# Expert stage of a gated cross-attention and mixture-of-experts block: one TensorE semaphore per step, down products two steps behind, one GpSimd clear behind each pair of result scatters

### What is the reference?

```python
x = x + tanh(g_xattn) * xattn(layernorm(x), ctx, mask, ...)
h0 = layernorm(x).reshape(-1, 256)
topk_idx, topk_w = router(h0, gate_w, e_bias)          # 6 of 32 experts for each token, weights sum to 2.5
combine = zeros(T, 32).at[arange(T)[:, None], topk_idx].add(topk_w)
h = relu(einsum('th,eih->tei', h0, up_w)) ** 2 * combine[:, :, None]      # 128 hidden values per expert
moe_out = einsum('tei,ehi->th', h, down_w)
shared = relu(h0 @ shared_up_w.T) ** 2 @ shared_down_w.T                  # 512 hidden values
x = x + tanh(g_ffn) * (moe_out + shared)
```

### What does the change do?

Three things are edited together, all in the expert stage.

1. **Signals of PE.** The semaphores `s_xtp`, `s_eup` and `s_edn` give way to one, `s_step`, that PE raises once at the end of each step, behind its last instruction. Waits for rows_t, up or down of a pair become waits for a step's end.
2. **Order.** A step p is now down(p-2), up(p), rows_t(p+2), so the down product of a pair comes one step later, and there is one step more. ACT's and DVE's `save_out` move with it (ACT now in even steps, DVE in odd ones), `pick_rows` moves from odd steps to the following even ones, and the part loads move by one step. down(p) now waits for both engines' saves of pair p - 2 by a semaphore.
3. **POOL.** `pause()` moves out of the inner loop: scatter, scatter, clear for every pair.

```diff
-PART_LOAD = {DONE[1] + 4 + 12 * t // 5: t for t in range(24)}
-PART_LOAD.update({DONE[6] + 4 + 2 * i: 24 + i for i in range(4)})
+PART_LOAD = {DONE[1] + 5 + 12 * t // 5: t for t in range(24)}
+PART_LOAD.update({DONE[6] + 5 + 2 * i: 24 + i for i in range(4)})
...
+ROWS_T, UP, DOWN = 1, 3, 5
...
                 if p >= 6:
-                    sp.wait_ge(s_xtp, p - 5)
+                    sp.wait_ge(s_step, ROWS_T + p - 6)
                     sp.wait_ge(s_pick, (p - 6) // 2 + 1)
...
                         bounds_check=bound, oob_is_err=False).then_inc(s_ys[p % 8], 16)
-                    pause()
+                pause()
...
             def save_rows_t(p):
-                act.wait_ge(s_xtp, p + 1)
+                act.wait_ge(s_step, ROWS_T + p)
...
-            for p in range(N_PAIRS + 1):
+            for p in range(N_PAIRS + 2):
                 if p + 2 < N_PAIRS:
                     save_rows_t(p + 2)
                     copy_up(p + 2)
-                if p % 2:
-                    save_out(p - 1)
+                if p >= 2 and p % 2 == 0:
+                    save_out(p - 2)
...
             def relu_square(p):
-                dve.wait_ge(s_eup, p + 1)
+                dve.wait_ge(s_step, UP + p)
...
-            pick_rows(0)
-            for p in range(N_PAIRS + 1):
+            for p in range(N_PAIRS + 2):
                 if p < N_PAIRS:
                     relu_square(p)
-                if p >= 2 and p % 2 == 0:
-                    save_out(p - 1)
-                if p % 2 and p + 1 < N_PAIRS:
-                    pick_rows((p + 1) // 2)
+                if p >= 3 and p % 2:
+                    save_out(p - 2)
+                if p % 2 == 0 and p < N_PAIRS:
+                    pick_rows(p // 2)
...
                 if p < 2:
                     pe.wait_ge(s_acc, 2 * GAP - 1 + p)
-                elif p % 2 == 0:
-                    pe.wait_ge(s_ey[0], p // 2)
+                else:
+                    pe.wait_ge(s_ey[p % 2], p // 2)
...
-            rows_t(0)
-            rows_t(1)
-            for p in range(N_PAIRS + 1):
+            rows_t(0).then_inc(s_step, 1)
+            rows_t(1).then_inc(s_step, 1)
+            for p in range(N_PAIRS + 2):
+                if p >= 2:
+                    last = expert_down(p - 2)
                 if p < N_PAIRS:
-                    expert_up(p)
+                    last = expert_up(p)
                 if p + 2 < N_PAIRS:
-                    rows_t(p + 2)
-                if p >= 1:
-                    expert_down(p - 1)
+                    last = rows_t(p + 2)
+                last.then_inc(s_step, 1)
```

More of the change, by code:

```diff
@@ L272, in flamingo_block @@
         s_ld = [sem(f"rows_loaded_{i}") for i in range(6)]
-        s_xtp = sem("rows_t_psum")
+        s_step = sem("expert_steps_done")
         s_xts = sem("rows_t")
-        s_eup = sem("expert_hidden_psum")
         s_ewu = sem("expert_up_weights_copied")
         s_eht = sem("expert_hidden_t")
-        s_edn = sem("expert_out_psum")
         s_ey = [sem(f"expert_out_by_{e}") for e in ("act", "dve")]
@@ L370, in _ @@
                     store(PART_LOAD[p - 13])
-            sp.wait_ge(s_edn, N_PAIRS)
+            sp.wait_ge(s_step, DOWN + N_PAIRS - 1)
             for i in range(N_LAST):
@@ L608, in save_out @@
             def save_out(p):
-                act.wait_ge(s_edn, p + 1)
+                act.wait_ge(s_step, DOWN + p)
                 act.wait_ge(s_pick, p // 2 + 1)
@@ L996, in save_out @@
             def save_out(p):
-                dve.wait_ge(s_edn, p + 1)
+                dve.wait_ge(s_step, DOWN + p)
                 if p == 7:
@@ L1033, in _ @@
                 for step in range(3):
-                    if p + 3 + step > N_PAIRS:
+                    if p + 3 + step > N_PAIRS + 1:
                         add_parts(t, step)
@@ L1356, in rows_t @@
                                                   ring[:, p % 6, j, c * P:(c + 1) * P], ident)
-                ins.then_inc(s_xtp, 1)
+                return ins
             def expert(p, j):
@@ L1369, in expert_up @@
                                 start=c == 0, stop=c == KC - 1, skip_group_check=True)
-                ins.then_inc(s_eup, 1)
+                return ins
             def expert_down(p):
@@ L1384, in expert_down @@
                             start=True, stop=True, skip_group_check=True)
-                ins.then_inc(s_edn, 1)
-            rows_t(0)
-            rows_t(1)
-            for p in range(N_PAIRS + 1):
+                return ins
+            rows_t(0).then_inc(s_step, 1)
[3 more added lines that the diff above has]
+                    last = expert_down(p - 2)
                 if p < N_PAIRS:
-                    expert_up(p)
+                    last = expert_up(p)
                 if p + 2 < N_PAIRS:
-                    rows_t(p + 2)
-                if p >= 1:
-                    expert_down(p - 1)
+                    last = rows_t(p + 2)
+                last.then_inc(s_step, 1)
                 if p in SHARED_STEP:
```

### Where does the old version spend its time?

One profiled execution on the slowest core, in us unless ns is written; L12 is line 12 of the kernel. 1 busy time (PEld: TensorE's weight loads), 2 busy tenths in 40 slices (PEclk: granted clock), 3 DMA queues, 4 the chain that ended last, 5 costly groups with the idle time before them and its releaser, 6 DMA issues.

```text
span 829.7 us, 17903 instructions
## 1 busy us (share of the span) xinstructions
PE 723.2 (87%) x5420; PEld 614.9 (74%) x5420; DVE 530.7 (64%) x1744; ACT 417.2 (50%) x1251; POOL 655.3 (79%) x903
## 2 busy tenths in 40 slices
PE   5979999989898989889989999999499889859875
PEld 4868888878787878766648889998388778738754
DVE  1765566878778686865541566664288777757662
ACT  1367566655565555535322677665376554626410
POOL 1254435798989898998888888888888888888883
PEclk9999999999998999989989999999699999988998
DMA  9900001332222222426468566665699998879644
GB/s 301 331 3 2 2 1 50 104 130 84 83 77 77 83 77 89 165 89 235 147 228 264 163 207 191 183 201 173 215 288 329 310 295 276 273 244 306 212 156 133
DMA packets 77662, 140.53 MB, mean 169 GB/s; under 512 B 13686, under 2 KB 60033, under 8 KB 77056
## 3 DMA queue, kind: packets, MB, share of 16 engines
q1 hardware_dynamic: 50896, 63.26, 25.3%
q0 software_dynamic: 19968, 52.34, 17.2%
q10 hardware_dynamic: 6704, 23.80, 9.2%
HBM read 73.80 MB, written 69.73 MB: 173 GB/s over the span
## 4 chain that ended last, share of the span: by engine, by line
POOL 47%; PE 22%; DVE 10%; issue 9%; DVEq 5%; DMA 3%; ACT 2%; ACTq 0%; POOLq 0%; SPq 0%
POOL token_parts L452 24%; POOL bias_o L423 13%; POOL routed_rows L429 10%; PE ps L1179 4%; PE ps L1168 4%; PE ps L1070 3%; PE ps L1155 2%; PE ps L1120 2%; PE ps L1091 2%; PE ps L1082 1%; DVEq L743 1%; DVE nmax L719 1%; DVEq L734 1%; DMA mid<-in_ctx_t 1%; ACT att L508 1%
## 5 line engine op out<-in xcount | busy, mean ns | idle before, releaser
L423 POOL MEMSET bias_o<- 128x320 bf16 x416 | 164.3, 395 | 0.1
L429 POOL DMA_INDIRECT routed_rows<-x_n,slots x120 | 125.0, 1042 | 25.1 <-issue 19.7
L1382 PE MATMUL ps<-big,att 128*128 x448 | 121.5, 395 | 18.5 <-DVE att L994 17.5
L1367 PEld LDWEIGHTS ps<-att 128*128 128x128 f32 x832 | 111.7, 196 | 33.8 <-ACT att L592 23.9
L1367 PE MATMUL ps<-att 128*128 128x128 f32 x832 | 113.0, 280 | 22.4 <-ACT att L605 22.4
L452 POOL DMA_INDIRECT token_parts<-hid,place x112 | 112.8, 1007 | 18.5 <-issue 18.2
L592 ACT ACTIVATE att<-ps 128x512 f32<-128x512 f32 x104 | 62.1, 597 | 87.1 <-PE ps L1355 54.0
L1382 PEld LDWEIGHTS ps<-big,att 128*128 128x128 f32 x448 | 78.2, 195 | 30.9 <-issue 24.1
L605 ACT ACTIVATE att<-big 128x256 f32 x224 | 80.4, 411 | 1.4 <-issue 1.0
L508 ACT ACTIVATE att<-ps,nmax 128x154 f32<-128x154 f32 x176 | 65.8, 405 | 28.7 <-DVE nmax L719 28.7
L518 ACT ACTIVATE att<-ps 128x512 f32<-128x512 f32 (+1 forms) x96 | 48.1, 552 | 49.6 <-PE ps L1155 49.4
(11 more groups left out here) (243 smaller groups left out, 1495.8 us busy)
## 6 DMA issues: line engine op xcount, KB each, us to landing
mid<-routed_rows SPq DMA_DIRECT2D x224, 138.0 KB
big<-token_parts ACTq DMA_DIRECT2D x19, 768.0 KB, 6.8
x_n<-token_parts ACTq DMA_DIRECT2D x9, 768.0 KB
routed_rows<-pad_row SPq DMA_DIRECT2D x1, 4416.0 KB
routed_rows<-pad_row SPq DMA_DIRECT2D x32, 138.0 KB
big<-in_x SPq DMA_DIRECT2D x4, 1024.0 KB, 15.6
big<-in_w_moe SPq DMA_DIRECT2D x2, 2048.0 KB, 9.3
big<-in_w_moe SPq DMA_DIRECT2D x1, 4096.0 KB, 14.2
```

The lines of the kernel that those rows point to most:

```text
L423: nc.gpsimd.memset(bias_o[:].bitcast(BF16)[:, 0:PAUSE], 0.0).then_inc(s_pause, 1)
L429: nc.gpsimd.indirect_dma_start(rows, bass.IndirectOffsetOnAxis(ap=slots[:, t, k:k + 1], axis=0), normed(t), None).then_inc(s_sca[t // TB % ...
L1367: ins = M(ps[:, 2 + p % 2, j * P:(j + 1) * P], w_up[p % 2][:, j, c * P:(c + 1) * P], xt(p)[:, j * 256 + c * P:j * 256 + (c + 1) * P], star ...
L1382: ins = M(ps[:, 6 + p % 2, j * D:(j + 1) * D], h_t[:, p % 2, j * P:(j + 1) * P], w_exp[:, bass.ds(e, 1), 256:512].rearrange("p a n -> p (a ...
```

### What were the times without the change?

| | us |
|---|---|
| median of 3 runs (832.5 to 833.61) | 833.47 |
| the profiled execution's own time | 831.86 |
| its span, first to last instruction | 829.7 |
| PE busy / DVE busy / ACT busy / POOL busy | 723.2 / 530.7 / 417.2 / 655.3 |
| expert stage, first result scatter to the end of the last | 468.08 to 816.85 |

### What happened to the run time?

The kernel now needs 3.2% less time.

The changed kernel takes 807.3 us (median, 801.99 to 808.68), the kernel before 832.99 in the same comparison: a ratio of 0.968, 95% interval 0.964 to 0.973, or 25.7 us less. The forecast was 40 less, 793 us, with 775 to 805 for its likeliest case; the measured time lies 2 us above that and inside the range of 8 in 10.

The account below looks back on a forecast made before the run. POOL was taken to bound the kernel in the expert stage: 112 x 0.38 = 42.6 us less, plus 1.2 (first result) and 1.0 (tail), is 40.4 less, 791.5 profiled, 793 us median. Range of 8 in 10: 772 to 842.

Parts of the forecast that it names:

- upstream's takeover: Expert stage: DVE, a landing or a part load stalls PE and POOL runs dry; 803 to 825 us, chance 15%.
- the forecast's case: Expert stage: POOL goes on setting the pace at 2.5 to 2.8 us a pair, 770 to 805 us, chance 50%.
- POOL bounds the stage: Expert stage: POOL only alternates scatter and clear, 3.06 us a pair, so whatever is saved on POOL moves the end.
- The clears, 0.38 us each: POOL's result scatters: 112 clears go, each saving 0.38 us, so a pair takes 2.68 us; 42.6 us less in all.
- The longer scatters stay at 0.10 a pair: POOL, pairs 44 to 104: scatters beside DVE additions stay longer, 0.10 us a pair, so a pair takes 2.78 us.
- The first result, +1.2 us: Start of the result scatters: the first result is signalled a step later, moving its scatter by half a step, +1.2 us.
- Upstream keeps up: PE, DVE and DMA deliver a pair every 2.54 us up to pair 44 and 2.70 beyond, under POOL's 2.68 and 2.78.
- the later refill of the ring: Ring of rows: refilled a step later, with four steps or 10 us left for a load.
- POOL's lag behind the saves: Expert stage: POOL's lag behind DVE's saves shrinks to 2 to 8 us in place of 20.
- The tail: After the last scatter: 12.9 us unchanged, but PE's last shared products end up to 4 us behind the load; 1 us taken.
- Nothing gained: POOL: a scatter behind a scatter must wait about as long as the clear took, 0.55 us; 833 + 2, chance 10%.
- Slower: POOL: a scatter directly behind a scatter is penalised, losing from 1.36 us for the second; 844 or 862 us, chance 25%.

Follow-up runs that it names:

- experiment 1: Kernel before with one clear behind each pair of result scatters, in the old order with three PE signals; 807.27 us, ratio 0.972.
- experiment 4: Kernel before, in the old order, with no clear behind any result scatter; 784.12 us, ratio 0.942.
- experiment 5: Kernel before with each clear behind a result scatter cut from 320 to 16 values per partition; 785.43 us, ratio 0.942.
- experiment 3: Changed kernel, in the new order, with no clear in the result scatters at all; 796.42 us, ratio 0.961 to the kernel before.
- experiment 8: Experiment 3 with DVE's pick_rows put back a step earlier; 789.44 us, ratio 0.949 to the kernel before.
- experiment 6: Experiment 4 with the clears behind the 192 scatters of routed rows removed too; 759.32 us, ratio 0.912 to the kernel before.
- experiment 9: Experiment 3 with ACT's save ahead of its copies and the picks a step earlier; 787.50 us, ratio 0.947 to the kernel before.

### Why was the prediction right, and what was mis-sized?

**The number.** 25.7 of the 40 us came, and the time lies inside the range of 8 in 10. By its number alone it could be the second rival, upstream's takeover (803 to 825); by its mechanism, POOL setting the pace without a wait behind its second pair, it is the forecast's case, whose own bounds it passes a little, 2.83 and 2.92 us a pair where 2.5 to 2.8 were given, and 807 us where 805 was the limit. One of the signs that were named for being wrong also came: the second scatter is late. The bound and the direction were reasoned; that the range held owes something to its width. Its takeover end of 825 isn't worked out from terms that the prediction names.

**POOL bounds the stage, and the clears' removal moves the end: right.** The last scatter ended 23.4 us earlier, experiment 1 gives it to the clears alone, and experiments 4 and 5 show that it goes on by the same rule.

**The clears, 0.38 us each: the step that was off.** The prediction kept "the 0.17 for the second scatter", as every scatter in the trace started 0.16 or 0.17 behind what stood before it. But nothing in that trace stood before a scatter except clears and a few multiplies. The hand-over from scatter to scatter is 0.30, so each removed clear brings 0.24 and 112 of them 26.9 us instead of 42.6. These 15.7 us are most of the 18 by which the last scatter came later than forecast (793.4 against 775.5). The 2.82 us lie between the two bounds that were given, 2.51 and 3.31, but the value chosen between them, 2.68, was taken on too little.

**The longer scatters stay at 0.10 a pair: right.** B is 2.92 where the period is 2.82; 23 of the 224 scatters are longer than 1.03 us, 27 before.

**The first result, +1.2 us: it was 2.6.** Two results are late, not one. Between two executions of unlike kernels this start differs by itself: 469.0 in experiment 1 and 470.4 in 5, both in the old order, against 468.1 before. Here POOL was through with the routed rows at 469.29, 1.4 us later than before (467.92), which no part of the change touches. The rest is the wait of 1.42 where 0.16 stood, and that is the forecast's 1.2; the 0.82 us for the second pair is what it had left out.

**Upstream keeps up: right.** POOL waited for no save after its second pair, and with the clears gone in the old order it still waited for none (experiment 1). In the new order PE did wait for ACT's save, as the working feared:

```profile
487.77 1.13 PE L1380 MATMUL ps<-big,att 128*128 x4 [0.21 <-ACT x_n L615]
```

DVE's saves of pairs 5 and 43 lie at 482.33 and 583.18, 2.65 us a pair, which is the figure of the prediction for a shortfall of 0.2 in every second step; POOL's 2.82 hid it. The part of the working that costed the later refill of the ring at nothing ("four steps or 10 us left") was wrong in itself: experiments 3 and 8 price it at 7 us or more once POOL's period is 2.57. In the changed kernel PE already waited 4.5 us in all for such rows, and POOL's 2.82 hid it.

**POOL's lag behind the saves: 9.4 us at pair 43** (583.18 to 592.55), not the 2 to 8 forecast. Both were slower than in the working, POOL with 2.82 us a pair instead of 2.68 and upstream with 2.65 instead of 2.54. It was 19.5 before.

**The tail: 1 us more was forecast, 0.4 less came** (12.4 after the last scatter, 12.9 before); PE's last shared products still ended under POOL's last scatters (791.9 against 793.4), though in experiment 1 they ended 1.0 us behind them.

**The rivals.** "Nothing gained" needed a hand-over of 0.55 us, and it is 0.30. "Slower" needed a second scatter of 1.36; in the run of 224 without a clear (experiment 4) 191 took 0.98 to 1.03, and the 33 longer ones are of the kind of the earlier trace rows. The argument for it, that the clear's one effect is distance and so distance must be worth something, was no evidence: no run here found a use for these clears. By the medians the 224 of the stage cost 47 us (experiment 4), 0.21 each, and the 192 outside it another 25 (experiment 6), 0.13 each.

### What carries over to other kernels?

The price of removing an instruction from a full queue is the new distance between its neighbours, and where the trace doesn't show these neighbours side by side, the range has to carry that; a small run with the filler cut short (experiment 5) measures it. A change that reorders upstream work while another engine is the bound looks free, and its cost appears with the next improvement: measure the parts apart, and again once the bound is lifted. When an engine's filler is proved useless in one stage, look for it in the others, above all where a short but awaited instruction shares the queue.

### What did the runs show of the hardware?

An indirect scatter on POOL is followed by the next one 0.30 to 0.31 us later, whereas a clear starts 0.02 us before the scatter's end and the next scatter 0.17 behind the clear. A clear of 128x16 bf16 took 0.14 us, one of 128x320 0.38 to 0.42. Whether the 0.30 belongs to the scatter before or to the one behind it stays open, as experiment 5 fits both.

In the kernel before, each of the 27 result scatters longer than 1.03 us began while DVE ran an operation on two SBUF operands, as in the earlier trace rows. Beside the additions of lines 1011 to 1016, those that began with 0.17 to 0.9 us of the addition left ended 0.85 to 0.87 us behind the addition (1.16 us long with 0.30 left, 1.61 with 0.75), and those with 0.13 or less left took the usual 0.98 to 0.99; two that began with 0.45 us or the whole of it left took 0.98 all the same. The Trainium skill (SBUF — State Buffer, who interferes with whom) says that a DVE instruction with two SBUF inputs contends with a GpSimd instruction that reads SBUF, and not with one that only writes it. The clears, which only write, stayed at 0.39 to 0.41 beside the same additions, and the trace agrees there. It agrees for the scatters if they count as readers, since their indices lie in SBUF; no run moved the indices, so that this is the reason isn't shown. The same section holds, as an inference, that a `tensor_tensor` spares the issuing of such DMAs, which needs only to write; for indirect ones the 27 scatters say otherwise.

A scatter's own length didn't depend on how full the DMA was: between 620 and 740 us in experiment 4, at a share of 0.97 and 335 GB/s, 63 of 86 scatters took the 0.98 to 1.03 us that they took before the part loads, and all 33 longer ones of that kernel began beside a DVE operation on two SBUF operands:

```profile
620.00:740.00 120.00, 115.61 (x763) 102.92 (x762) 104.96 (x304) 73.83 (x181) 93.78 (x87) 1.00 0.97 335
```

The B of 2.76 to 2.77 us a pair that experiments 4, 5, 6, 8 and 9 share is 2.57 to 2.58 of POOL plus longer scatters: in experiment 4 the scatters of these 60 pairs are 11.1 us longer in all than 0.985 each, 0.18 a pair. That leaves nothing for the nearly full DMA in this kernel. The same sum was 5.7 us before and 5.6 in the changed kernel, so "the longer scatters stay at 0.10 a pair" held for this change, and not for the next step.
